# GNN layer kernel: V of the last ten edge columns in the softmax stage, scores and key scattered as rows of their own

## The chip, the cores and the metric

One core of a Trainium2 chip runs the whole program. The metric is the device time of one execution in microseconds (us). Before the change it is 3119.25 us, the median of three runs (3119.15 to 3120.21).

## The reference

There are 50,000 nodes and 12,500 edges, 256 numbers wide, with 4 heads of 64. Cut to what matters (biases, the layer norms and the feed-forward part come after it):

```python
Q = concat(h_n[src], h_e) @ Wq + bq                  # 12500 x 256, inner size 512
K, V = split(concat(h_n[dst], h_e) @ Wkv + bkv)      # 12500 x 256 each
scores = sum_over_head(Q * K) / sqrt(64)             # 12500 x 4
attn = softmax of scores over the edges with the same src
out = segment_sum(attn * V, src) @ Wo + bo           # 50000 x 256
h = layernorm(h_n + out); h = layernorm(h + ffn(h)); result = layernorm(x + h)
```

`ffn` is 256 to 1024 to 256 with GELU. All of it is in float32.

## The kernel before

The program has three stages, one after the other, with a barrier on all engines between them, since each is a block of its own with its own tiles.

**`project_stage` (lines 95 to 879)** works on 98 columns of 128 edges, in 25 groups of J = 4 columns (the last has two). It counts where each edge belongs when the edges are sorted by source (`pos_i`, the place of each edge), and computes Q, K and V of each column. float32 products are made of three float32r products (high by high, high by low, low by high), so a column takes 12 matmuls for Q (`queries`, 256 wide) and 12 for K and V together (`keys_values`, 512 wide, K in the first half), both through `rows_of` (lines 423 to 425). For the next group PE turns the gathered inputs (`turn`, line 410), ACT copies the high part (`high`, line 537) and DVE makes the low part (`low`, line 740) of `in_hi` and `in_lo`, which have two slots by the group's parity. For each column PE also runs three matmuls for the places (`find`, lines 459, 460, 448), with ACT's `seen_hi` and DVE's `seen_lo` before them and DVE's `take` behind. DVE multiplies Q by K (`multiply`, line 748) and sums by head (`scores`, line 829); ACT copies V out (`value_rows`, line 566) and the key (`keys_out`, line 572). A row of an edge in the tile `row` has 261 numbers: V, four scores, the key. POOL issues for group s in this order: eight gathers of inputs for group s + 2 (`gather`, line 357), then four scatters of group s - 1 (`scatter`, line 369), each an indirect DMA that puts 128 rows of 1044 bytes at their sorted places of `edge_rows` in DRAM. The order on PE, ACT and DVE is written out by hand, column by column (lines 496 to 531, 604 to 690, 835 to 879). `p_q` and `p_kv` have two banks each; ACT puts the bias in a bank (`key_value_bias`, line 558) once V of the column two before has been copied out.

**`attend_stage` (lines 882 to 1246)** reads scores and keys back sorted (`sc`, line 975: a strided load of 12,544 pieces of 20 bytes; `prev`, line 976: 127 keys) and makes the softmax on tiles of 98 numbers per partition. This chain goes between DVE, PE and ACT in small steps: DVE's scans, PE's transposes of the ends of each lane (lines 1066 to 1073), ACT's exponentials, and it ends in `share` (line 1209) and `fade`. SP writes them to DRAM and reads them back in another layout (`a_all`, `fade_all`). V is loaded by `load_v` (`vt`, line 971), five groups of 512 KB ahead, the first five right behind `prev`. Then 25 groups follow: POOL multiplies V by the share (`wv`, line 1055), PE turns (line 1082), PE spreads the fades (line 1093), DVE scans (`num`, line 1228), PE projects by Wo (line 1104), DVE adds the bias (`y`), and SP stores `attn_rows`. Between the softmax steps and the first turn PE also runs 32 matmuls one column wide for a bias (line 1111).

**`node_stage` (lines 1249 to the end)** takes the 50,000 nodes in 98 groups through the norms and the feed-forward part. It is not touched.

## Time and profile before

| what | value |
|---|---|
| median of three runs | 3119.25 us |
| the profiled execution: its time / its span | 3118.44 / 3116.5 us |
| project stage | 0 to 587.7 us |
| softmax part, up to the first `wv` | 587.7 to 620.7 us |
| groups of the attend stage | 620.7 to about 757 us |
| node stage | about 757 to 3116.5 us |
| PE / PEld / DVE / ACT / POOL busy, share of the span | 97 / 85 / 75 / 60 / 54 % |
| mean granted clock of PE | 0.985 |

PE is TensorE's matmuls, PEld its weight loads, DVE the vector engine, ACT the scalar engine, POOL GpSimd, SP the engine that issues most DMAs. The shares are of the whole span; the stages that the change touches are a quarter of it, so they are read by stretches and by the timeline. The granted clock is a share of full speed: 1.00 is 2.4 GHz and 0.50 is 1.2 GHz. In the timeline a matmul's time is from its start to its modelled end, longer than the step to the next one, so a rate is read from the starts.

### The profile page before, as it was taken

What the parts mean: (1) busy time and instruction counts of PE and PEld (TensorE: products, weight loads), DVE (VectorE), ACT (ScalarE), POOL (GpSimd) and SP (SyncE); (2) the same over time, 40 slices, a digit from 0 to 9 for tenths busy, and PEclk for the clock granted to TensorE, in tenths of its full rate; (3) what the DMA queues carried; (4) which work ended last, traced back from release to release, by engine and by line L of the source; (5) the groups of instructions that cost most, each with busy time, mean ns of one, the idle gap of its engine ahead of it and who ended that gap; (6) DMA issues with size and microseconds to landing.
All of it is one profiled execution on the core that took longest, in us unless ns stands there. A gap on an engine that the chain in (4) does not pass through costs nothing. (4 is left out here: it accounts for less than half of the span.)

```text
span 3116.5 us, 62144 instructions
## 1 busy us (share of the span) xinstructions
PE 3010.3 (97%) x18935; PEld 2657.7 (85%) x18935; DVE 2323.6 (75%) x6666; ACT 1879.0 (60%) x3458; POOL 1677.4 (54%) x1124
## 2 busy tenths in 40 slices
PE   7999999597999999999999999999999999999996
PEld 5888888475899889899889999999999998998996
DVE  7666666476677777777777777777777777777776
ACT  5555555222566666666666666666666666666665
POOL 4565554134565555556555555655555565565551
PEclk9999999798999999999999999999999999999998
DMA  4433343364121111112111111211111121111111
GB/s 129 143 118 118 116 118 101 74 180 148 27 60 46 46 46 58 46 46 58 45 46 48 56 46 45 59 45 46 50 54 46 45 59 45 46 53 50 46 46 43
DMA packets 154527, 210.08 MB, mean 67 GB/s; under 512 B 63705, under 2 KB 113051, under 8 KB 154421
## 3 DMA queue, kind: packets, MB, share of 16 engines
q1 hardware_dynamic: 121504, 158.55, 17.6%
q0 software_dynamic: 32928, 50.34, 5.6%
q8 instruction: 51, 0.84, 0.1%
q14 instruction: 44, 0.35, 0.0%
HBM read 170.59 MB, written 77.92 MB: 80 GB/s over the span
## 5 line engine op out<-in xcount | busy, mean ns | idle before, releaser
L1495 ACT ACTIVATE p_a<-p_a,b_c 128x512 f32<-128x512 f32 (+1 forms) x784 | 513.0, 654 | 718.6 <-PE p_a L1430 706.3
L1542 DVE TENSOR_TENSOR a_lo<-p_a,a_hi 128x512 fp32r<-128x512 f32 (+1 forms) x784 | 538.3, 687 | 435.0 <-ACT a_hi L1501 412.1
L1444 PE MATMUL p_f<-w_hi,a_hi 128*128 128x256 f32 x3136 | 788.7, 284 | 6.7 <-DVE t_sb L1553 1.0
L1446 PE MATMUL p_f<-w_lo,a_hi 128*128 128x256 f32 x3136 | 781.1, 282 | 0.0
L1379 POOL DMA_INDIRECT z<-attn_rows,slot x392 | 398.3, 1016 | 458.1 <-ACT z L1486 341.1
L1444 PEld LDWEIGHTS p_f<-w_hi,a_hi 128*128 128x128 f32 x3136 | 589.5, 188 | 48.3 <-issue 16.3
L1425 PE MATMUL p_a<-h_hi,w_hi 128*128 128x512 f32 x1568 | 618.8, 395 | 0.7 <-ACT h_hi L1530 0.7
L1426 PE MATMUL p_a<-h_hi,w_lo 128*128 128x512 f32 x1568 | 614.3, 392 | 0.0
L1446 PEld LDWEIGHTS p_f<-w_lo,a_hi 128*128 128x128 f32 x3136 | 588.7, 188 | 28.2
L1389 POOL TENSOR_TENSOR x<-xt,be_r 128x1024 f32<-128x1024 f32 x98 | 235.7, 2406 | 528.3 <-DVE r L1661 528.2
L1501 ACT ACTIVATE a_hi<-p_a 128x512 fp32r<-128x512 f32 (+1 forms) x784 | 468.0, 597 | 71.5
L1449 PE MATMUL p_f<-w_hi,a_lo 128*128 128x256 f32 x3136 | 505.7, 283 | 0.0
L1430 PE MATMUL p_a<-h_lo,w_hi 128*128 128x512 f32 x1568 | 488.2, 392 | 0.0
L1449 PEld LDWEIGHTS p_f<-w_hi,a_lo 128*128 128x128 f32 x3136 | 428.0, 188 | 0.0
L1430 PEld LDWEIGHTS p_a<-h_lo,w_hi 128*128 128x128 f32 x1568 | 294.6, 188 | 68.5
L1425 PEld LDWEIGHTS p_a<-h_hi,w_hi 128*128 128x128 f32 x1568 | 295.8, 189 | 36.4 <-ACT h_hi L1530 1.1
L1426 PEld LDWEIGHTS p_a<-h_hi,w_lo 128*128 128x128 f32 x1568 | 295.1, 188 | 33.5
L1401 POOL TENSOR_TENSOR nh<-nh,b_r 128x1024 f32<-128x1024 f32 x98 | 235.4, 2402 | 7.7
L1398 POOL TENSOR_TENSOR nh<-n,g_r 128x1024 f32<-128x1024 f32 x98 | 237.3, 2422 | 2.5 <-DVE n L1635 2.5
L1408 POOL TENSOR_TENSOR z<-xt,z 128x1024 f32<-128x1024 f32 x96 | 230.6, 2402 | 0.0
L1509 ACT ACTIVATE n<-t_sb,nmr,ya 128x256 f32<-128x256 f32 x392 | 202.7, 590 | 8.8 <-DVE nmr L1625 8.8
L1519 ACT ACTIVATE o<-r,nmr,ya 128x256 f32<-128x256 f32 x392 | 202.8, 590 | 5.0 <-DVE nmr L1625 5.0
(202 smaller groups left out, 4908.6 us busy)
## 6 DMA issues: line engine op xcount, KB each, us to landing
xt<-in_x_dram SPq DMA_DIRECT2D x97, 512.0 KB, 4.2
out_dram<-o SPq DMA_DIRECT2D x97, 512.0 KB, 4.8
got<-in_edge_attr_dram SPq DMA_DIRECT2D x24, 512.0 KB, 3.9
vt<-edge_rows SPq DMA_DIRECT2D x24, 512.0 KB, 5.0
attn_rows<-y SPq DMA_DIRECT2D x24, 512.0 KB, 3.1
z<-attn_rows,slot POOLq DMA_INDIRECT x392, 2.5
key_bc<-key_row SPq DMA_DIRECT2D x24, 256.0 KB, 3.5
high_bc<-high_row SPq DMA_DIRECT2D x24, 128.0 KB, 2.9
```

Of the source, the lines that this page charges most:

```text
L1379: pool.indirect_dma_start(z[0:q, u, j, :], None, attn_rows, bass.IndirectOffsetOnAxis(ap=slot[0:q, u, j:j + 1], axis=0), bounds_check=E_PA ...
L1389: pool.tensor_tensor(x2[0:q, u, :, :], xt[0:q, u, :, :], be2_r[0:q, :].unsqueeze(1).to_broadcast([q, J, D]), ALU.add).then_inc(n_x2, 1)
L1398: pool.tensor_tensor(nh[0:q, 1 - u, :, :], n1[0:q, 1 - u, :, :], g1_r[0:q, :].unsqueeze(1).to_broadcast([q, J, D]), ALU.mult).then_inc(n_g ...
L1425: pe.matmul(p_a[f % RING][:, 0:n], hi, h_hi[:, u, k, 0:n], start=(k == 0), stop=False)
L1426: pe.matmul(p_a[f % RING][:, 0:n], lo, h_hi[:, u, k, 0:n], start=False, stop=False)
L1430: mm = pe.matmul(p_a[f % RING][:, 0:n], w1_hi[:, k, f * P:(f + 1) * P], h_lo[:, u, k, 0:n], start=False, stop=(k == KD - 1))
L1444: pe.matmul(acc, tile, w2_hi[:, f, :], start=(f == 0 and j % 2 == 0), stop=False, skip_group_check=True)
L1446: pe.matmul(acc, tile, w2_lo[:, f, :], start=False, stop=False, skip_group_check=True)
L1449: mm = pe.matmul(p_f[j // 2][0:q, j % 2, :], a_lo[:, s, j * q:(j + 1) * q], w2_hi[:, f, :], start=False, stop=(f == NF - 1), skip_group_ch ...
L1495: act.activation(p_a[s][:, 0:n], p_a[s][:, 0:n], ACT.Gelu, bias=b1_c[:, f:f + 1]).then_inc(n_a32, 1)
L1501: act.activation(a_hi[:, s, 0:n], p_a[s][:, 0:n], ACT.Copy).then_inc(n_ahi, 1)
L1542: dve.tensor_tensor(a_lo[:, s, 0:n], p_a[s][:, 0:n], a_hi[:, s, 0:n].bitcast(F32), ALU.subtract).then_inc(n_alo, 1)
```

## The change

T = 98, so LATE = 22 is the first of the last three groups, and LATE_T = 10 the number of their columns (88 to 97).

- In the project stage `keys_values` of these ten columns makes K alone (256 wide), `key_value_bias` fills only K's half, `value_rows` does nothing for them, and the bank is free once Q by K has been multiplied.
- The inputs of the last three groups stay in tiles that outlive the stage (`Shared`, with Wkv, its bias and `pos_i`); the last group has a tile of its own, `last_in`, where st_q and st_w were.
- Scores and key of each edge go to a tile `score` and by a scatter of their own to `score_rows` (20 bytes a row); `edge_rows` now has rows of 1024 bytes, scattered in the project stage for groups 0 to 21 alone.
- The attend stage loads `sc` from `score_rows`, where each partition's 98 rows are 1960 contiguous bytes, ahead of SP's wait for `t_zero`. PE clears four banks and computes the V of ten columns (12 matmuls each, 256 wide): three ahead of the first transposes, four ahead of those of `end_d`, three ahead of the 32 narrow matmuls. ACT fills the bias, copies V out, and POOL scatters the ten columns.
- SP's first `load_v` waits until all ten have landed, and stands behind the three `put_fade`; the other four stand behind the first `fade_all` load.

```diff
-    edge_rows = nc.dram_tensor("edge_rows", (E_PAD, ROW), F32).ap()
+    edge_rows = nc.dram_tensor("edge_rows", (E_PAD, D), F32).ap()
+    score_rows = nc.dram_tensor("score_rows", (E_PAD, HEADS + 1), F32).ap()
...
             def scatter(g):
                 b = g % KEEP
                 pool.wait_ge(s_posi, g + 1)
-                pool.wait_ge(e_vo, g * J + columns_of(g))
+                if g < LATE:
+                    pool.wait_ge(e_vo, g * J + columns_of(g))
                 pool.wait_ge(e_so, pair_count(g))
                 pool.wait_ge(e_id, g + 1)
                 for j in range(columns_of(g)):
+                    pool.indirect_dma_start(
+                        score_rows, bass.IndirectOffsetOnAxis(ap=pos_i[:, g * J + j:g * J + j + 1], axis=0),
+                        score[:, b, j, :], None).then_inc(e_scat[b], 16)
+                for j in range(columns_of(g) if g < LATE else 0):
                     pool.indirect_dma_start(
...
-                    rows_of(g, j, p_kv[t % 2][:], wkv_hi, wkv_lo, ((2, 4), (3, 5), (0, 2), (1, 3)), e_kv, only)
+                    n = 2 * D if g < LATE else D
+                    rows_of(g, j, p_kv[t % 2][:, 0:n], wkv_hi[:, :, 0:n], wkv_lo[:, :, 0:n], ((2, 4), (3, 5), (0, 2), (1, 3)), e_kv, only)
...
                 if t < T:
-                    if t >= 2:
+                    n = 2 * D if t < LATE * J else D
+                    if t >= 2 and t - 2 < LATE * J:
                         act.wait_ge(e_vo, t - 1)
-                    act.activation(p_kv[t % 2][:], bkv_r[:], ACT.Copy).then_inc(e_bkv, 1)
+                    elif t >= 2:
+                        act.wait_ge(e_qk, t - 1)
+                    act.activation(p_kv[t % 2][:, 0:n], bkv_r[:, 0:n], ACT.Copy).then_inc(e_bkv, 1)
...
+            sp.dma_start(sc[:], score_rows.rearrange("(p t) c -> p t c", t=T)).then_inc(t_sc, 16)
             sp.wait_ge(t_zero, 1)
-            sp.dma_start(sc[:], edge_rows[:, D:ROW].rearrange("(p t) c -> p t c", t=T)).then_inc(t_sc, 16)
...
-            for g in range(AHEAD):
-                load_v(g)
...
             put_fade(2, fade_3, 0, lanes, t_near)
+            sp.wait_ge(l_put, 16 * LATE_T)
+            load_v(0)
             sp.wait_ge(t_near, 48)
             sp.dma_start(fade_all[:, 0:early],
                          fade_rows[:, :, 0:early].rearrange("h c n -> (h c) n")).then_inc(t_fade[0], 16)
+            for g in range(1, AHEAD):
+                load_v(g)
...
+            for i in range(LATE_T):
+                t = LATE * J + i
+                pool.wait_ge(l_row, i + 1)
+                pool.indirect_dma_start(edge_rows,
+                                        bass.IndirectOffsetOnAxis(ap=shared.pos_i[:, t:t + 1], axis=0),
+                                        late_rows[:, i, :], None).then_inc(l_put, 16)
...
+            def late_values(i):
+
+                g, j = LATE + i // J, i % J
+                acc = late_banks[i % 4][:, 0:D]
+                pe.wait_ge(l_bias, i + 1)
+                for k, c in ((2, 4), (3, 5), (0, 2), (1, 3)):
+                    hi, lo = (held(shared, g, c, j * P, (j + 1) * P, low) for low in (False, True))
+                    pe.matmul(acc, hi, shared.wkv_hi[:, k, D:2 * D], start=False, stop=False, skip_group_check=True)
+                    pe.matmul(acc, hi, shared.wkv_lo[:, k, D:2 * D], start=False, stop=False, skip_group_check=True)
+                    mm = pe.matmul(acc, lo, shared.wkv_hi[:, k, D:2 * D], start=False, stop=(k == 1),
+                                   skip_group_check=True)
+                mm.then_inc(l_v, 1)
+
+            for i in range(0, 3):
+                late_values(i)
             pe.wait_ge(t_v, ENDS_M)
             pe.transpose(p_lane[0:HEADS, 0:P], end_p[:], ident[:])
             pe.transpose(p_lane[0:HEADS, P:2 * P], end_m[:], ident[:]).then_inc(t_pe, 1)
             pe.wait_ge(t_v, LANE_M)
             pe.transpose(p_lane[:, 2 * P:2 * P + HEADS], lane_m[:, 0:P], ident[0:HEADS, 0:HEADS]).then_inc(t_pe, 1)
+            for i in range(3, 7):
+                late_values(i)
             pe.wait_ge(t_v, ENDS_D)
...
+            for i in range(7, LATE_T):
+                late_values(i)
             pe.wait_ge(t_w1, 16)
...
+            def late_out(i):
+                act.wait_ge(l_v, i + 1)
+                act.activation(late_rows[:, i, :], p_w[i // KD % 2][i % KD][:, 0:D], ACT.Copy).then_inc(l_row, 1)
+                act.wait_ge(l_row, i + 1)
+                late_bias(i + 4)
+
+            act.wait_ge(l_clear, 1)
+            for i in range(4):
+                late_bias(i)
+            for i in range(0, 3):
+                late_out(i)
             act.wait_ge(t_v, LANE_F)
             act.activation(lane_w[:], lane_f[:], ACT.Exp).then_inc(t_a, 1)
+            for i in range(3, 5):
+                late_out(i)
             act.wait_ge(t_v, FALLS)
             act.activation(decay[:], fall[:], ACT.Exp).then_inc(t_a, 1)
             act.activation(prob[:], rise[:], ACT.Exp).then_inc(t_a, 1)
+            for i in range(5, LATE_T):
+                late_out(i)
```

## Rows read from the trace of the kernel before

**Rows 1.** Windows: us, busy PE, PEld, DVE, ACT, POOL (instructions), granted clock, DMA share, GB/s.
```profile
400.00:500.00 100.00, 100.00 (x615) 83.87 (x614) 66.01 (x193) 53.83 (x133) 54.28 (x56) 1.00 0.38 113
588.00:622.00 34.00, 8.41 (x37) 7.43 (x37) 15.78 (x41) 2.31 (x5) 2.59 (x6) 0.50 0.72 126
```

**Rows 2.** Timeline, PE, last groups: start, us, engine, line, operation, tiles, count.
```profile
523.12 0.34 PE L459 MATMUL p_at<-seen_hi,high_at 128*128 128x391 bf16 x1
...
544.74 0.34 PE L459 MATMUL p_at<-seen_hi,high_at 128*128 128x391 bf16 x1
...
575.85 0.28 PE L423 MATMUL p_q<-wq_hi,in_hi 128*128 128x256 f32 x1
576.21 0.28 PE L423 MATMUL p_q<-wq_hi,in_hi 128*128 128x256 f32 x1
...
577.63 0.39 PE L423 MATMUL p_kv<-wkv_hi,in_hi 128*128 128x512 f32 x1
...
578.33 0.39 PE L423 MATMUL p_kv<-wkv_hi,in_hi 128*128 128x512 f32 x1
...
579.73 0.34 PE L459 MATMUL p_at<-seen_hi,high_at 128*128 128x391 bf16 x1
```

**Rows 3.** Waits, 460 to 560 us: who waited for whom, total us, times, longest.
```profile
DVE seen_lo L798 <- ACT seen_hi L579: 16.0, 19, 0.8
```

**Rows 4.** Timeline, POOL, project stage (in brackets: idle before, and what ended it).
```profile
502.89 0.99 POOL L357 DMA_INDIRECT got<-in_x_dram,src_at  x1 [6.61 <-PE p_t L410]
...
516.92 0.97 POOL L369 DMA_INDIRECT edge_rows<-row,pos_i  x1 [0.30 <-issue]
...
535.92 0.99 POOL L369 DMA_INDIRECT edge_rows<-row,pos_i  x1 [1.84 <-issue]
...
574.98 0.97 POOL L369 DMA_INDIRECT edge_rows<-row,pos_i  x1 [15.52 <-DVE row L829]
...
582.19 0.96 POOL L369 DMA_INDIRECT edge_rows<-row,pos_i  x1 [2.42 <-ACT pos_i L588]
...
587.70 0.18 POOL L1036 MEMSET prev<- 128x98 f32 x1 [3.26 <-POOLq L110]
```

**Rows 5.** Timeline, all engines, from the last V copy to the first turn.
```profile
580.51 0.39 ACT L566 ACTIVATE row<-p_kv 128x256 f32<-128x256 f32 x1 [3.00 <-DVE qk L748]
...
588.59 6.65 SPq L976 DMA_DIRECT2D prev<-edge_rows  x1
...
597.96 0.25 DVE L1149 COPY prev<-sc 128x97 f32<-128x97 f32 x1 [16.29 <-DMA prev<-edge_rows]
...
600.88 0.37 PE L1066 MATMUL p_fd<-ident,end_p 128*4 128x128 f32 x1 [20.48 <-DVE end_m L1164]
...
602.28 0.27 PE L1069 MATMUL p_fd<-ident,lane_m 4*128 4x4 f32 x1 [0.81 <-DVE lane_m L1170]
...
608.40 0.37 PE L1071 MATMUL p_fd<-ident,end_d 128*4 128x128 f32 x1 [5.86 <-DVE end_d L1194]
...
609.47 6.99 PE L1111 MATMUL p_y<-be_c,w_sb 128*128 128x1 f32 x32
...
617.48 2.25 SPq L987 DMA_DIRECT2D fade_rows<-fade  x2
...
620.66 3.76 POOL L1055 TENSOR_TENSOR wv<-vt,a_all 128x1024 f32<-128x1024 f32 x2 [31.27 <-DMA a_all<-share_rows]
...
622.61 1.97 PE L1082 MATMUL p_w<-ident,wv 128*128 128x128 f32 x8 [6.15 <-POOL wv L1055]
```

**Rows 6.** Windows around the fall and the rise of the granted clock.
```profile
582.00:583.00 1.00, 0.00 (x0) 0.00 (x0) 0.00 (x0) 0.00 (x0) 0.81 (x1) 1.00 0.00 0
584.00:585.00 1.00, 0.00 (x0) 0.00 (x0) 0.00 (x0) 0.00 (x0) 0.43 (x1) 0.50 0.05 17
...
630.00:632.00 2.00, 2.00 (x6) 1.61 (x6) 1.10 (x1) 0.00 (x0) 0.00 (x0) 0.56 0.00 0
```

**Rows 7.** DMA issues, 0 to 900 us: count, KB each, median us from issue to landing.
```profile
got<-in_edge_attr_dram SPq DMA_DIRECT2D x24, 512.0 KB, 3.9
vt<-edge_rows SPq DMA_DIRECT2D x24, 512.0 KB, 5.0
...
edge_rows<-row,pos_i POOLq DMA_INDIRECT x98, 2.5
```

More of the change, by code:

```diff
@@ L44 @@
 KEEP = 3
+LATE = NGE - 3
+LATE_T = T - LATE * J
 GN = J * P
@@ L62, in columns_of, with held @@
     return min(J, T - g * J)
+Shared = namedtuple("Shared", "in_hi in_lo wkv_hi wkv_lo last_in bkv_r pos_i")
+def held(shared, g, c, lo, hi, low):
+    if g == NGE - 1:
+        at = (NC if low else 0) * 2 * P + c * 2 * P
+        return shared.last_in[:, at + lo:at + hi]
+    return (shared.in_lo if low else shared.in_hi)[:, g % 2, c, lo:hi]
 FirstGroups = namedtuple("FirstGroups", "g1_r be1_r b2_r slot xt z n_slot n_x n_z n_vec n_c2")
@@ L91, in build, with held_sb @@
         be2_r = sb("be2_r", [P, D])
-        project_stage(nc, x, src, dst, edge_attr, wq, bq, wkv, bkv, wo, w1, w2,
-                      ((b1_c, b1), (g1_c, ln1_g), (be1_c, ln1_b)),
-                      ((bo_r, bo), (g2_r, ln2_g), (be2_r, ln2_b)),
-                      wts, wo_sb, ident, b1_c, g1_c, be1_c, key_row, high_row, place_of_node, edge_rows)
+        with ExitStack() as late:
+            def held_sb(name, shape, dt=F32R):
+                return late.enter_context(nc.sbuf_tensor(name, shape, dt))
+            tiles = [held_sb("in_hi", [P, 2, NC, GE]), held_sb("in_lo", [P, 2, NC, GE]),
+                     held_sb("wkv_hi", [P, 2 * KD, 2 * D]), held_sb("wkv_lo", [P, 2 * KD, 2 * D])]
+            rows_tiles = [held_sb("bkv_r", [P, 2 * D], F32), held_sb("pos_i", [P, T], I32)]
+            with nc.sbuf_tensor("st_q", [P, 2 * KD, D], F32) as st_q, nc.sbuf_tensor("st_w", [P, 4 * 2 * D], F32) as st_w:
+                pass
+            shared = Shared(*tiles, held_sb("last_in", [P, 2 * NC * 2 * P]), *rows_tiles)
+            project_stage(nc, x, src, dst, edge_attr, wq, bq, wkv, bkv, wo, w1, w2,
+                          ((b1_c, b1), (g1_c, ln1_g), (be1_c, ln1_b)),
+                          ((bo_r, bo), (g2_r, ln2_g), (be2_r, ln2_b)),
+                          wts, wo_sb, ident, b1_c, g1_c, be1_c, key_row, high_row, place_of_node, edge_rows, score_rows, shared, st_q, st_w)
         first = FirstGroups(*(sb(name, shape, dt) for name, shape, dt in (
@@ L170, in project_stage @@
         pos = sb("pos", [P, T])
-        pos_i = sb("pos_i", [P, T], I32)
         got = sb("got", [P, 2, 3, J, D])
-        in_hi = sb("in_hi", [P, 2, NC, GE], F32R)
-        in_lo = sb("in_lo", [P, 2, NC, GE], F32R)
         q_sb = sb("q_sb", [P, 2, D])
         qk = sb("qk", [P, J, D])
-        row = sb("row", [P, KEEP, J, ROW])
+        row = sb("row", [P, KEEP, J, D])
+        score = sb("score", [P, KEEP, J, HEADS + 1])
         p_t = [pb(f"p_t{i}") for i in range(2)]
@@ L259, in scat_count @@
         def scat_count(g):
-            return sum(16 * columns_of(i) for i in range(g % KEEP, g + 1, KEEP))
+            return sum((2 if i < LATE else 1) * 16 * columns_of(i) for i in range(g % KEEP, g + 1, KEEP))
         def pair_count(g):
@@ L565, in value_rows @@
                     act.wait_ge(e_scat[b], scat_count(g - KEEP))
-                act.activation(row[:, b, j, 0:D], p_kv[t % 2][:, D:2 * D], ACT.Copy).then_inc(e_vo, 1)
+                act.activation(row[:, b, j, :], p_kv[t % 2][:, D:2 * D], ACT.Copy).then_inc(e_vo, 1)
             def keys_out(g):
@@ L571, in keys_out @@
                     act.wait_ge(e_scat[b], scat_count(g - KEEP))
-                act.activation(row[:, b, 0:n, D + HEADS:ROW], key_c[:, g * J:g * J + n].unsqueeze(2),
+                act.activation(score[:, b, 0:n, HEADS:HEADS + 1], key_c[:, g * J:g * J + n].unsqueeze(2),
                                ACT.Copy).then_inc(e_id, 1)
@@ L828, in scores @@
                     dve.wait_ge(e_scat[b], scat_count(g - KEEP))
-                dve.tensor_reduce(row[:, b, 2 * i:2 * i + w, D:D + HEADS],
+                dve.tensor_reduce(score[:, b, 2 * i:2 * i + w, 0:HEADS],
                                   qk[:, 2 * i:2 * i + w, :].rearrange("p j (h d) -> p j h d", d=HD),
@@ L893, in sem @@
             return ctx.enter_context(nc.semaphore(name))
+        vt = sb("vt", [P, AHEAD, J, D])
+        fade_sb = sb("fade_sb", [P, 2, KD, GE])
+        wv = sb("wv", [P, 2, J, D])
+        num = sb("num", [P, 2, KD, GE])
+        y = sb("y", [P, 2, J, D])
+        fade_all = sb("fade_all", [HEADS * PIECES, E_PAD], BF16)
+        late_rows = sb("late_rows", [P, LATE_T, D])
         sc = sb("sc", [P, T, HEADS + 1])
@@ L948, in attend_stage @@
         t_near = sem("t_near")
+        l_clear = sem("l_clear")
+        l_bias = sem("l_bias")
+        l_v = sem("l_v")
+        l_row = sem("l_row")
+        l_put = sem("l_put")
         g_v = [sem(f"g_v{i}") for i in range(AHEAD)]
@@ L1064, in _ @@
         def _(pe):
+            late_banks = [p_w[u][m] for u in range(2) for m in range(KD)]
+            for bank in late_banks:
+                mm = pe.matmul(bank[:, 0:P], ident[:], ident[:], start=True, stop=True)
+                mm = pe.matmul(bank[:, P:2 * P], ident[:], ident[:], start=False, stop=True, skip_group_check=True)
+            mm.then_inc(l_clear, 1)
+            def late_values(i):
[3 more added lines that the diff above has]
+                for k, c in ((2, 4), (3, 5), (0, 2), (1, 3)):
+                    hi, lo = (held(shared, g, c, j * P, (j + 1) * P, low) for low in (False, True))
+                    pe.matmul(acc, hi, shared.wkv_hi[:, k, D:2 * D], start=False, stop=False, skip_group_check=True)
[5 more added lines that the diff above has]
+                late_values(i)
             pe.wait_ge(t_v, ENDS_M)
```

46 lines of the change are left out of this document (22 added, 24 removed).

## The prediction, on record before the result

> **What bounds the kernel now.** I read the busy shares of the page first (PE 97%), then the windows by stage, because the change touches only the first 620 us. In the project stage PE is busy 100 of 100 us at clock 1.00, DVE 66, ACT 54 and POOL 54 [rows 1]: PE's instruction stream sets the pace there, 21.62 us for four columns (544.74 - 523.12) [rows 2]. From 588 to 622 us no engine is full: PE works 8.4 of 34 us at clock 0.50 and DVE 15.8 [rows 1]. What sets this part is read from the timeline, as a chain of small steps: the loads of `sc` and `prev`, DVE's first step at 597.96, PE's transposes at 600.88, 602.28 and 608.40, the shares written and read back, and POOL's first `wv` at 620.66 [rows 5]. I count this part from T, the stage's first instruction at 587.70 [rows 4]; the first `wv` is at T + 32.96. Node stage and the steady groups of the attend stage stay as they are, so the result is the shift of the project stage's end plus the shift of the first `wv` against T.
>
> **1. Narrow K for ten columns.** Three matmuls 512 wide take 578.33 - 577.63 = 0.70 us, three 256 wide 576.21 - 575.85 = 0.36 us, both at full clock [rows 2]. A column has four such triples, so it loses 4 x 0.34 = 1.36 us of PE and ten columns 13.6 us. Does another engine then set the pace? A column's period goes from 21.62 / 4 = 5.41 to 4.05 us. DVE works 66.01 us in 100, so 3.57 us a column [rows 1], and waits 0.84 us (16.0 / 19) for `seen_hi` in each [rows 3]; part of that wait is ACT's V copy of 0.39 us [rows 5] which goes for these columns, so 3.57 + 0.45 = 4.02 us are needed in the first late group, which is a tie. In the last two groups the low parts to be made are half as wide or none, and DVE has room. ACT has 2.9 us of work a column, less the V copy. I take a loss of 0.6 us; bounds 0 and 4 x (0.84 + 3.57 - 4.05) + 1 = 2.4 us. PE's end comes 13.0 us earlier (11.2 to 13.6).
>
> **2. 98 more scatters on POOL.** Each indirect DMA takes POOL about 0.98 us plus 0.30 us of issue. Twelve of a group run from 502.89 to 516.92 + 0.97 = 15.0 us, and POOL then waits 6.61 us for PE's turns [rows 4]. Sixteen take 15.0 + 4 x 1.28 = 20.1 of 21.62 us: hidden, with 1.5 us left. This is the cover that may be gone; its price is in the rivals. Should the 20-byte rows be cheaper to issue than those of 1044 bytes, nothing is gained either, since POOL is not what PE waits for. The gathers stand ahead of the new scatters in each group, so PE's inputs come at the same time. At the tail, the last four score scatters of group 23 begin at 574.98 and the last group's are released 7.2 us later, at 582.19 [rows 4]; with some 1.8 narrower columns between them that is 4.8 us, less than 4 x 1.28 = 5.1, so the end waits 0.3 us more (0 to 1). From the last scatter's release to T it takes 5.5 us (587.70 - 582.19) [rows 4], half of it the landing (2.5 us [rows 7]); smaller rows may save some tenths, a slower write may cost as much; I take nothing (bounds -0.5 and +1). T comes 13.0 - 0.3 = 12.7 us earlier (9.5 to 14).
>
> **3. `sc` contiguous.** Now `prev`'s issue alone takes 6.65 us on SP, as its queue is full of the 12,544 pieces of `sc`, and DVE starts at T + 10.26 [rows 5]. With 128 pieces of 1960 bytes, SP is through both issues by T + 1.2, and 245 KB should land in the 3.9 us of a 512 KB load [rows 7] or less; I take DVE's start at T + 4.6 (3.7 to 10.3, the upper end being no change). PE's first transposes come 2.92 us later (600.88 - 597.96) [rows 5], so they could run at T + 7.5.
>
> **4. V of ten columns on PE in between.** PE ends its project work some 7.5 us before T (579.73 + 0.5 against 587.70 [rows 2, 4]), and in the kernel before it was at clock 1.00 at 582 to 583 and at 0.50 at 584 to 585, where it had nothing to do [rows 6]. So it starts here at 0.50. It started work at 622.61 [rows 5] and 630 to 632 still shows 0.56 [rows 6]; I put the rise here too at some 8 us after the start. Eight clearing matmuls: 0.25 us each by 1.97 / 8 [rows 5] up to 0.43; I take 0.43, so T + 0.3 + 3.4 = 3.7, with ACT's bias T + 4.2. At half clock a 256-wide matmul is put at 2 x 0.12 = 0.24 us: 19 until T + 8.7, the other 17 of the first three columns at 0.12, 2.0 us. End T + 10.7 against the 7.5 at which the transposes could run. From 600.88 to 602.28 is 1.4 us, plus 0.3 for the last transpose: four columns from T + 12.4, 48 x 0.12 = 5.8 us, end T + 18.2. The chain needs 608.40 - 602.28 = 6.12 us for its own part, also T + 18.2, and ACT, which has two late copies and biases (4 x 0.39) queued ahead of `decay`, adds 0.5: T + 18.7. Three more columns end at 18.7 + 1.2 + 4.3 = T + 24.2. The 32 narrow matmuls come behind (7 us at half clock [rows 5]) and are done by T + 31, before the first turn.
>
> **5. V's way to `wv`.** ACT copies the tenth column by T + 24.7, POOL's DMA takes 1.3 us to issue and 2.5 to land: T + 28. SP comes to this wait behind the fades, 617.48 + 2.25 = 619.73 [rows 5], which is 11.33 us after 608.40, so at T + 30.0: the wait is over by then. `load_v(0)` goes out and lands 3.9 to 5.0 us later [rows 7]: T + 34 to 35; `a_all`, now the last to come for `wv`, is there by T + 31. I take the first `wv` at T + 34.2, 1.2 us later than now. Bounds: full clock from the start and a 3.1 us landing give T + 30; `sc` no faster and a slow landing T + 37.5. What is queued behind SP's new wait is `fade_all` (needed after the first turn, ready) and the four other `load_v`, 0.5 us of issue each; the second `wv` starts 1.9 us behind the first (3.76 / 2 [rows 5]) and its V has just landed. The rest of the fades leave 2 to 3 us later but are needed from group 6. PE idles again before the first turn, so it begins at 0.50 as before: no gain.
>
> **Sum.** 12.7 - 1.2 = 11.5 us less. The profiled execution took 3118.44 us, 1.94 over its span and 0.8 below the median of the runs shown; 3119.25 - 11.5 = 3107.8 us. About 0.2% (6.2 us) is what a measurement of this kernel can tell from no change.
>
> **Rivals.** *The clock stays low in the softmax part.* The 34 us of [rows 1] had 0.50 throughout, with 7 us of narrow matmuls in a row that did not raise it. Against it: here PE works nearly without pause and wide. All at 0.24 us: first three columns end at T + 12.8, the next four at 14.5 + 11.5 = T + 26, the last three at T + 36, V landed T + 40, `load_v` T + 44: 11 us later than now instead of 1.2. The gain would be 12.7 - 11 = 1.7 us: 3117.5, no change.
>
> *DVE sets the pace of the late columns* and keeps them at 4.7 us or more through waits between engines that the tie in part 1 leaves out. For it: 66% busy and in-order queues. Against it: the order by hand makes `seen_lo` a column ahead, so PE stalls only once DVE is 1 to 2 us behind. Then some 7 of the 13.6 us come through: 3114.
>
> *POOL sets the pace of the project stage*, the rival on the other side. The trace has one issue gap of 1.84 us instead of 0.30 (535.92 [rows 4]), so a scatter can take 2.83 us from start to start. POOL is the bound as soon as a score scatter takes over 1.28 + 1.5 / 4 = 1.65 us, and over some 20 groups the gain of 11.5 us is gone at 1.65 + 11.5 / 80 = 1.8 us. At 2.83 us it would be 4 x 1.18 = 4.7 us a group, 94 us in all, and the kernel at 3202. Against it: all others of its kind take 1.25 to 1.35 us, and their cost does not look like one of bytes, as gathers of 1024 and scatters of 1044 bytes take the same. The Trainium skill (DMA: Bandwidth & Descriptors, Specifications) says that below 512 B the DMA engines do a read-modify-write, which speaks against rows of 20 bytes; by it each of the new rows reads before it writes. No trace here shows such a write by POOL; if it filled the queue, it would be this rival, and if it only lengthened the landing, the 1 us at the end of part 2.
>
> **Chances.** Forecast 0.74 (its own range 3103.5 to 3112), low clock 0.10, DVE's pace 0.08, POOL's pace 0.06, rest 0.02. The range reaches to the DVE case and up to the low-clock case: 3103.5 to 3116.5. Faster by over 0.2% (below 3113.0): the forecast nearly whole and a part of the DVE case, 0.74. Slower: POOL's pace, 0.06. Within 0.2%: 0.20.
>
> **What would show it.** Step 1: the places' matmuls of the last groups stand 4.1, 3.8 and 3.4 us apart, and T is near 575. Step 2: POOL's idle time before the gathers is near 1.5 us, not 0.3, and the period is still 21.6 us. Step 3: DVE's first step is at T + 4 to 5. Step 4: the first transposes wait for PE's own queue, and the clock is 1.00 before T + 12. Step 5: the first `wv` at T + 34 is released by the load of `vt`, no longer by `a_all`. The prediction is wrong if the period grows, if the clock stays at 0.50 to T + 30, or if `wv` starts after T + 38.

## The result and the profile after

The kernel after takes 3100.74 us (median; 3099.97 to 3101.78), the kernel before, timed beside it, 3119.73 us. The ratio is 0.9934 (95% interval 0.9918 to 0.995): 19 us faster where 11.5 were forecast, and below the range of 3103.5 to 3116.5 us. A second timing of the same kernel, `ref_after` below, gave 3099.97 us and 0.9934 (0.992 to 0.9947). Runs named with no ratio below are single executions, whose whole times differ by several us for the same kernel, so only their stretches are used.

The profiled execution took 3100.67 us (span 3098.9, granted clock 0.987). These are the windows of it that answer to [rows 1], with one of 5 us ahead of the softmax part and three around the clock's rise.

```profile
400.00:500.00 100.00, 100.00 (x622) 84.40 (x621) 66.22 (x189) 53.27 (x129) 73.32 (x75) 1.00 0.38 115
565.00:570.00 5.00, 0.00 (x0) 0.00 (x0) 0.00 (x0) 0.00 (x0) 1.48 (x2) 0.50 0.01 1
570.00:575.00 5.00, 3.46 (x16) 3.49 (x16) 0.24 (x2) 0.00 (x0) 1.55 (x6) 0.50 0.32 63
575.00:576.00 1.00, 0.52 (x4) 0.23 (x4) 0.93 (x5) 0.67 (x3) 0.00 (x0) 0.90 0.60 242
576.00:580.00 4.00, 4.00 (x35) 4.00 (x35) 1.57 (x7) 2.18 (x7) 1.38 (x2) 1.00 0.53 217
571.00:605.00 34.00, 24.14 (x173) 23.05 (x173) 16.05 (x41) 9.60 (x25) 11.72 (x17) 0.80 0.39 119
```

PE is still full in the project stage and POOL went from 54 to 73 us in 100. The first window also holds the surprise: 622 matmuls in 100 us where the kernel before made 615. The softmax part has PE busy 24 of 34 us instead of 8.4.

The timeline of PE, project stage, shows the size of it. `p_seen` is the third of the three matmuls that end a column; four columns apart is one group. The last one, at 562.21, is column 97, so the one at 524.50 is column 87, and the ten late columns are those behind it.

```profile
503.11 0.33 PE L472 MATMUL p_seen<-one_low,one_high 128*128 128x391 bf16 x1
...
523.93 0.39 PE L448 MATMUL p_kv<-wkv_hi,in_lo 128*128 128x512 f32 x1
...
524.50 0.33 PE L472 MATMUL p_seen<-one_low,one_high 128*128 128x391 bf16 x1
...
526.47 0.36 PE L446 MATMUL p_kv<-wkv_hi,in_hi 128*128 128x256 f32 x1
...
528.32 0.33 PE L472 MATMUL p_seen<-one_low,one_high 128*128 128x391 bf16 x1
...
562.21 0.33 PE L472 MATMUL p_seen<-one_low,one_high 128*128 128x391 bf16 x1
```

A group of full width takes 524.50 - 503.11 = 21.39 us; in [rows 2] it took 21.62. The `p_kv` matmuls are 512 wide up to 524.50 and 256 wide behind it. The first late column takes 528.32 - 524.50 = 3.82 us and all ten 562.21 - 524.50 = 37.71, in the three groups 4.03, 3.71 and 3.39 us a column (forecast 4.1, 3.8 and 3.4). In the kernel before, the same ten take 51.43 us:

```profile
528.65 0.33 PE L448 MATMUL p_seen<-one_low,one_high 128*128 128x391 bf16 x1
...
580.08 0.33 PE L448 MATMUL p_seen<-one_low,one_high 128*128 128x391 bf16 x1
```

POOL, from the timeline: before a group's gathers, at the last scatters, and at the first instruction of the attend stage (T, now 571.50), for [rows 4].

```profile
499.03 0.99 POOL L376 DMA_INDIRECT got<-in_x_dram,src_at  x1 [1.13 <-PE p_t L434]
...
559.45 0.96 POOL L389 DMA_INDIRECT score_rows<-score,pos_i  x1 [10.02 <-issue]
...
565.82 0.96 POOL L389 DMA_INDIRECT score_rows<-score,pos_i  x1 [0.31 <-issue]
571.50 0.18 POOL L1076 MEMSET prev<- 128x98 f32 x1 [4.72 <-POOLq L133]
```

The idle time before the gathers is 1.13 us, where 1.5 were forecast for the old period of 21.62. A scatter of 20-byte rows takes POOL 0.97 + 0.30 us, as one of 1044 bytes did. The last line is the second surprise: from the last scatter's end to T it was 3.26 us, now it is 4.72.

The softmax part up to the first turn, all engines, for [rows 5].

```profile
571.50 0.32 SPq L1012 DMA_DIRECT2D sc<-score_rows  x1
571.87 0.28 SPq L1014 DMA_DIRECT2D prev<-score_rows  x1
574.76 0.25 DVE L1241 COPY prev<-sc 128x97 f32<-128x97 f32 x1 [10.95 <-DMA prev<-score_rows]
577.47 0.17 DVE L1256 COPY end_m<-top 128x4 f32<-128x4 f32 x1
580.18 0.27 PE L1133 MATMUL p_fd<-ident,end_p 128*4 128x128 f32 x1
587.92 0.27 PE L1140 MATMUL p_fd<-ident,end_d 128*4 128x128 f32 x1 [0.37 <-DVE end_d L1286]
594.17 1.08 POOL L1091 DMA_INDIRECT edge_rows<-late_rows,pos_i  x1 [0.46 <-ACT late_rows L1205]
596.88 2.45 SPq L1023 DMA_DIRECT2D fade_rows<-fade  x2
599.37 0.43 SPq L1009 DMA_DIRECT2D vt<-edge_rows  x1
604.65 3.76 POOL L1101 TENSOR_TENSOR wv<-vt,a_all 128x1024 f32<-128x1024 f32 x2 [9.40 <-DMA vt<-edge_rows]
```

`prev` is issued in 0.28 instead of 6.65 us and DVE starts at T + 3.26 instead of T + 10.26. The first transposes stand at T + 8.68 without a wait in brackets: `end_m` was ready at T + 6.1, so they waited in PE's own queue. `wv` starts at T + 33.15, released by the load of `vt`.

From the same views of both kernels the span's 17.6 us divide as follows (the first places' matmul, which starts at 63.21 before and 64.10 after, is the zero of the second and third line).

| part | before | after | difference |
|---|---|---|---|
| start to the first places' matmul | 63.21 | 64.10 | +0.9 |
| from there to PE's last `p_seen` | 516.87 | 498.11 | -18.8 |
| from there to T | 7.62 | 9.29 | +1.7 |
| T to the first `wv` | 32.96 | 33.15 | +0.2 |
| first `wv` to PE's first matmul of the node stage | 150.65 | 149.33 | -1.3 |
| from there to the end | 2345.2 | 2344.9 | -0.3 |

### The profile page after: what moved, and what is told of

It is laid out like the page before. It is cut to its first block and busy times, and to the rows that moved or that the text cites. A ratio compares the mean times of both kernels' runs of the same rounds, so it can differ in the third digit from the quotient of the medians.

```text
span 3098.9 us, 62522 instructions
## 1 busy us (share of the span) xinstructions
PE 3009.5 (97%) x19071; PEld 2668.3 (86%) x19071; DVE 2323.8 (75%) x6666; ACT 1880.2 (61%) x3468; POOL 1773.9 (57%) x1222
```

## The experiments

Below, "PE's stretch" is the second line of the table, "end wait" the time from the end of the project stage's last scatter to T, and `wv` the first of them, counted from T.

**Parts of the change alone.**

`e1_place`: the kernel before, with the order of the tiles changed and no instruction else.

```diff
+        in_hi, in_lo = sb("in_hi", ...), sb("in_lo", ...)
+        wts["kv"] = (sb("wkv_hi", ...), sb("wkv_lo", ...))
+        bkv_r, pos_i, st_q, st_w = ...
+        wts["q"] = (sb("wq_hi", ...), sb("wq_lo", ...))
```

> The kernel before with one thing of the change: in_hi, in_lo, wkv_hi, wkv_lo, bkv_r, pos_i, st_q and st_w stand at the head of the project stage's tiles, in the order of the changed kernel; no instruction differs. Theory (place): the group period in the project stage fell from 21.62 to 21.39 us because PE reads its operands from other addresses, so the period is 21.39 us here too and T (the attend stage's first instruction) is 4 to 5 us earlier, near 583. Rival (traffic): it fell because of the shorter rows or their scatters, so the period stays 21.62 us and T stays at 587.7.

Measured: ratio 0.9986 (0.9977 to 0.9995). The period is 21.39 us, PE's stretch 512.42: 4.45 us shorter. This part of the 18.8 has nothing to do with V or with the scatters.

`e2_split`: scores and key scattered on their own and `sc` contiguous, tiles and V as before.

```diff
-        row = sb("row", [P, KEEP, J, ROW])
+        row = sb("row", [P, KEEP, J, D])
+        score = sb("score", [P, KEEP, J, HEADS + 1])
```

> The kernel before with one thing of the change: scores and key scattered as rows of 20 bytes of their own, sc and prev read from them; V of all columns in the project stage, tiles where they were, V's scatters the last of each group. Theory (place): period 21.62 us; rival (traffic): 21.39 us. Landing: if 20-byte rows are what lengthened the way from the last scatter to T (3.27 us before, 4.72 us after, counted from the last scatter's end), the score scatters end 2.5 us before the V ones here and it is back at 3.3 us; if it is something of the late columns the same holds; if it stays at 4.7 us although V rows go last, the count of scatters or the queue is the cause. The tail has two more scatters than before, 2.5 us. DVE's first step is at T + 3.3 instead of T + 10.3, and the first wv at T + 26 instead of T + 33, so the kernel is 4 to 6 us faster than before.

Measured: ratio 0.9995 (0.9986 to 1.0004), nothing gained where 4 to 6 us were expected. Period 21.61 us. The first `wv` comes at T + 26.05, 6.9 us earlier, but T itself stands 531.49 us behind the first places' matmul instead of 524.49: 7.0 later. Its POOL timeline shows why.

```profile
579.00 0.97 POOL L371 DMA_INDIRECT score_rows<-score,pos_i  x1 [0.31 <-issue]
580.27 0.97 POOL L375 DMA_INDIRECT edge_rows<-row,pos_i  x1 [0.30 <-issue]
...
589.18 0.97 POOL L375 DMA_INDIRECT edge_rows<-row,pos_i  x1 [0.30 <-issue]
595.69 0.18 POOL L1042 MEMSET prev<- 128x98 f32 x1 [5.54 <-POOLq L111]
```

The last two groups need twelve scatters in a row, and the last ends 4.7 us later than before, counted from the first places' matmul (590.15 - 64.20 against 584.43 - 63.21); the end wait adds 2.3. So the contiguous `sc` pays only together with the late V, which takes V's scatters off this tail.

`e5_fullkv`: the kernel after, with K and V of all columns still made 512 wide in the project stage; V's half is not used for the last ten.

```diff
-                    n = 2 * D if g < LATE else D
+                    n = 2 * D
```

> The changed kernel, but K and V of the last ten columns are both computed (512 wide) in the project stage; the V computed there is not used, V still comes from the softmax stage. Theory (PE sets the pace of the late columns): the 13.8 us between the places' matmuls of the last ten columns come back, T is 13 to 14 us later than in the changed kernel (585), the rest is unchanged, 3114 us. Rival (DVE's pace): less than 8 us come back.

Measured: 3114.62 us, ratio 0.997 (0.9959 to 0.9982). In its timeline the first places' matmul stands at 62.84, and these are the `p_seen` of columns 87 and 97:

```profile
523.27 0.33 PE L472 MATMUL p_seen<-one_low,one_high 128*128 128x391 bf16 x1
...
574.21 0.33 PE L472 MATMUL p_seen<-one_low,one_high 128*128 128x391 bf16 x1
```

PE's stretch is 511.37, so narrow K is worth 13.26 us. The ten columns take 50.94 us here and 37.71 in the kernel after, 1.32 us a column less where 1.36 were forecast; in the kernel after PE waits for no other engine in these ten columns, so nothing was lost to DVE.

**A wait that the new scatters took away.** PE's stretch of `e5_fullkv` is 1.05 us under that of `e1_place` (511.37 against 512.42). It is one group: columns 24 to 27 take 22.63 us in `e1_place` and 21.44 in `e5_fullkv`; in the kernel before they take 22.44, where all other groups from column 4 to 91 take 21.61 or 21.62. In the kernel before, POOL makes the low part of the last weights (`w_lo`) in this group. A DVE step that takes 0.35 us elsewhere takes 2.62 while `w_lo` runs, and PE has its one wait between 100 and 575 us. The lines are from the timelines of POOL and DVE and from PE's waits:

```profile
192.88 4.62 POOL L376 TENSOR_TENSOR w_lo<-st_w,w_hi 128x2048 fp32r<-128x2048 f32 x1
```

```profile
195.03 2.62 DVE L791 SCALAR_TENSOR_TENSOR junk_d<-key_bc,key_c,below 128x128 bf16<-128x128 f32 x1
```

```profile
PE p_t L410 <- DVE in_lo L740: 0.6, 1, 0.6
```

In the kernel after, four more scatters stand ahead of `w_lo`, so it runs 4.3 us later, counted from the first places' matmul. It then meets another DVE step, which is longer too, but PE does not wait for it:

```profile
198.10 4.62 POOL L400 TENSOR_TENSOR w_lo<-st_w,w_hi 128x2048 fp32r<-128x2048 f32 x1
```

```profile
200.36 2.52 DVE L819 TENSOR_SCALAR high_at<-high_bc,iota_p 128x512 bf16<-128x512 bf16 x1
```

Three runs further down separate it, with all tiles where the kernel before has them: with second scatters in all of groups 0 to 21 (`e10_twice`) or in 0 to 10 alone (`e13_half`) the group takes 21.6 us and PE's stretch 516.04, and with them in 11 to 21 alone (`e15_half_b`) 22.44 and 516.88, as before. Why the two engines' steps get in each other's way is not shown.

`e6_thin`: the kernel after with three of the 12 matmuls of each late column; V of the last ten columns is not computed in full.

```diff
-                for k, c in ((2, 4), (3, 5), (0, 2), (1, 3)):
+                for k, c in ((1, 3),):
```

> The changed kernel with nine of the twelve matmuls of each late V column left out (the last triple stays), so V of these columns is incomplete. Theory: late V holds the softmax chain only ahead of the first transposes (they ran at T + 8.7 where DVE was ready at T + 6.2), so the first wv is 2 to 3 us earlier, at T + 30.5, unless the clock, which would now stay at 0.50 with less work, takes some of it back. Rival: V's own way through the scatters and load_v sets the first wv; since it is ready far earlier too, the first wv would then come at the time of a_all, T + 29 or earlier.

Measured: 3099.12 us, ratio 0.9919 (0.9904 to 0.9934), with `ref_after` at 0.9934 (0.992 to 0.9947). First transposes at T + 6.12, those of `end_d` at T + 13.57, `wv` at T + 29.77 instead of 32.3 to 33.15. Making V late costs this part 2.5 to 3.4 us, and 2.6 of them (8.69 against 6.12, DVE being ready then) stand ahead of the first transposes. The whole time does not tell these 2 to 3 us apart (the intervals overlap); the timeline does.

`e3_row64`: the kernel after with score rows 64 bytes apart, of which `sc` reads 20.

```diff
-    score_rows = nc.dram_tensor("score_rows", (E_PAD, HEADS + 1), F32).ap()
+    score_rows = nc.dram_tensor("score_rows", (E_PAD, WIDE), F32).ap()
```

> The changed kernel with rows of 64 bytes instead of 20 in score_rows (16 numbers, of which 11 are zeros), so sc is again read as 12,544 pieces of 20 bytes. Two questions. Stage end: POOL's drain ended 4.5 us after its last scatter in all kernels whose last scatters are score rows, 3.0 us where they are rows of 1044 bytes. If short rows are the cause, it shrinks towards 3.0 us with 64 bytes or stays near 4.5 us if 64 is still short; if it is the number of scatters issued, it stays at 4.5 us exactly. Late V with a slow sc: DVE's first step is again at T + 10.3, the first transposes at T + 13.2, so PE's three columns are hidden whole, and the first wv is 13.2 - 8.7 = 4.5 us later than in the changed kernel, T + 37.6; the kernel is 4 to 5 us slower than the changed one. Rival: late V's own way sets the first wv, and it comes with less than 3 us of delay.

Measured: 3107.46 us, ratio 0.9957 (0.9942 to 0.9972), 7.5 us over `ref_after`. The timeline of SP and of DVE:

```profile
572.31 6.50 SPq L1021 DMA_DIRECT2D prev<-score_rows  x1
...
582.09 0.25 DVE L1248 COPY prev<-sc 128x97 f32<-128x97 f32 x1 [18.17 <-DMA prev<-score_rows]
```

`prev`'s issue takes 6.50 us again, DVE starts at T + 10.47, `wv` at T + 39.15, 6.0 to 6.8 us later than in the kernel after, where 4.5 were expected. DVE starts 7.2 us later and the first transposes 4.7 (T + 13.39), since the three late columns are now hidden, as expected. The rest is PE's clock: PE stands still for 4.6 us ahead of them, and the four late columns behind them run at the lower level.

```profile
586.00:588.00 2.00, 1.79 (x8) 1.77 (x9) 1.90 (x8) 0.31 (x1) 0.00 (x0) 0.50 0.00 0
588.00:592.00 4.00, 4.00 (x21) 4.00 (x20) 1.87 (x4) 0.84 (x3) 0.97 (x1) 0.50 0.08 33
```

```profile
595.02 0.27 PE L1147 MATMUL p_fd<-ident,end_d 128*4 128x128 f32 x1
```

From `lane_m`'s transpose to those of `end_d` it is 8.8 us here and 6.5 in the kernel after, and these stand in PE's own queue. So of the price of 12,544 pieces with V late, 2.3 us are the clock's. PE's stretch (498.10) and the end wait (4.72) are those of the kernel after, so neither comes from the size of a scattered row.

**The load of the first V.**

`ref_after` is the kernel after, unchanged, timed beside the next two.

> The changed kernel again, beside the kernel before, to have its ratio closer than from the first runs and to stand beside the three others of this group. All theories: 0.9935 to 0.9945 of the kernel before, 17 to 20 us less.

`e4_actload`: ACT issues the first load of V behind the late copies, so it does not stand behind SP's stores of fades; SP's wait for the late scatters moves behind `fade_all`.

```diff
+            act.wait_ge(l_put, 16 * LATE_T)
+            act.dma_start(vt[:, 0, :, :], ...).then_inc(g_v[0], 16)
```

> The changed kernel, but the load of V's first group is issued by ACT behind fade_2, after all ten late columns have landed; SP's wait for them stands behind fade_all. Theory (queue): in the changed kernel the ten columns had landed by about T + 26.5, and V's first load stood behind SP's three fades until T + 27.9 and landed only at T + 33.1, so from ACT it goes out at T + 26.5 and lands by T + 31.5: the first wv is 1.5 to 2.5 us earlier and the kernel 1.5 to 2.5 us faster. Rival: the landing is limited by what the DMA engines hold then (fades in small pieces), so it lands at T + 33 whatever queue it is in, and nothing changes.

`e9_244`: the same, with the late columns in batches of 2, 4 and 4 instead of 3, 4 and 3.

> The kernel with V's first load on ACT's queue, and late V in portions of two, four and four columns instead of three, four and three. Theory (PE's own queue holds the chain): the first transposes ran at T + 8.7 behind three columns where DVE was ready at T + 6.2; with two columns they run at T + 7.3, shares are 1.4 us earlier; V of the tenth column is made up to 1.4 us earlier or at the same time, so the first wv is up to 1.4 us earlier than with 3, 4, 3. Rival: V's landing sets the first wv, and it is unchanged.

Measured: 3101.46 us, ratio 0.9938 (0.9924 to 0.9951), and 3100.66, 0.9932 (0.9919 to 0.9946): no difference from `ref_after` (3099.97), where 1.5 to 2.5 us were expected of the first. The first `wv` did come earlier, at T + 30.97 and T + 30.34 against T + 33.15, and T + 32.31 in `ref_after`. (With two columns ahead of them, the first transposes of `e9_244` stand at T + 8.0, where 7.3 were expected.) POOL's timeline of the kernel after (which has its first pair of `wv` above) and, behind it, of `e4_actload`:

```profile
608.73 1.90 POOL L1101 TENSOR_TENSOR wv<-vt,a_all 128x1024 f32<-128x1024 f32 x1 [0.32 <-PE p_w L1151]
```

```profile
602.77 1.90 POOL L1100 TENSOR_TENSOR wv<-vt,a_all 128x1024 f32<-128x1024 f32 x1 [7.28 <-DMA a_all<-share_rows]
607.34 3.76 POOL L1100 TENSOR_TENSOR wv<-vt,a_all 128x1024 f32<-128x1024 f32 x2 [2.67 <-DMA vt<-edge_rows]
```

In `e4_actload` the second `wv` waits for its own V: 607.34 is T + 35.5, where the second of the kernel after starts at 604.65 + 3.76 / 2, T + 35.0 (T + 34.6 in `ref_after`). The gain of 1.3 to 2.2 us has become a wait one step on.

**Which tile's place shortens the period.** All are the kernel before with tiles declared in another order, but for `e12_kvfront`, which is the kernel after.

```text
 e7_inputs   in_hi, in_lo first; weights behind them; the rest as before
 e8_kvfirst  wkv ahead of wq; inputs at the end as before
 e11_swap    inputs first, weights where the inputs were, at the end
 e12_kvfront wkv first, inputs behind it (kernel after)
 e14_back    weights at the end, directly ahead of the inputs
```

> The kernel before, with the tiles in_hi and in_lo declared ahead of the edge weights instead of behind all others; nothing else. Theory (where the inputs lie sets the gap between a matmul and the one behind it that brings in new inputs): the period is 21.39 us as in e1_place, the hi-to-lo gap of p_kv 0.245 us, project stage's PE end 4.4 us earlier, execution near 3118.4 - 4 = 3114. Rival (it is the order of the weights, or the small tiles): period 21.62, gap 0.250, no change.

> The kernel before, with the key and value weights declared ahead of the query weights (8 KB apart in address); the inputs where they were. Theory of the inputs' place: period 21.62 us and gaps as before (0.250, 0.233, 0.236, 0.1445), execution as before. Rival (the weights' place counts): period 21.39 us.

> The kernel before, with in_hi and in_lo declared where the edge weights stood and the edge weights where the inputs stood, so that their places are exchanged and their distance is about the same. If the inputs' own low place is what counts: period 21.39 us. If the distance between inputs and weights counts (near is good): period 21.62 us or more, since they are as far apart as before. If the weights have to be low: longer than 21.62.

> The kernel after, with the two kinds of kept tiles in the other order: wkv_hi and wkv_lo first, in_hi and in_lo behind them (16 KB further on). If the shorter gaps come from the inputs lying near the front, whatever stands before them: period 21.39 us and the gap hi to lo of p_kv 0.245, execution as after. If they come from the inputs standing at this very place or ahead of the weights they meet: period 21.6 us, PE's end 4.4 us later, execution 3105.

> The kernel before, with the edge weights declared behind all small tiles, directly ahead of in_hi and in_lo: inputs and weights are neighbours, both at the far end. If what shortens the gaps is that inputs and weights lie near each other: period 21.39 us, hi-to-lo gap 0.245, PE's end 4.4 us earlier. If both have to lie near the front: period 21.6 us or more and no gain, as in e11_swap.

Measured, one execution of each. The gaps are means over some 290 matmuls of 100 to 480 us, from the start of the first of a triple (hi by w_hi) of `p_kv` to that of the second.

| kernel | inputs and weights | gap, us | PE's stretch, us |
|---|---|---|---|
| before | far apart | 0.2500 | 516.87 |
| `e2_split` | far apart | 0.2497 | 516.06 |
| `e8_kvfirst` | far apart | 0.2499 | 516.87 |
| `e11_swap` | exchanged, far apart | 0.2481 | 516.26 |
| `e1_place` | neighbours, front | 0.2453 | 512.42 |
| `e7_inputs` | neighbours, front | 0.2457 | 513.24 |
| `e14_back` | neighbours, end | 0.2449 | 512.28 |
| after | neighbours, front | 0.2447 | 498.11 |
| `e12_kvfront` | neighbours, front | 0.2449 | 498.14 |

This decides between "near the front" and "near each other". `e14_back` has the inputs where the kernel before has them and still gets the short gap; `e11_swap` has them at the front, far from the weights, and gets 0.2481, little of it. The PE timeline of `e14_back`, two columns that are one group apart, gives a period of 21.41 us:

```profile
503.09 0.33 PE L448 MATMUL p_seen<-one_low,one_high 128*128 128x391 bf16 x1
...
524.50 0.33 PE L448 MATMUL p_seen<-one_low,one_high 128*128 128x391 bf16 x1
```

PE's lines over 100 to 480 us, by shape, of the kernel before and then of `e14_back` (count, busy us, mean ns of one, idle us before):

```profile
L423 PE MATMUL p_kv<-wkv_hi,in_hi 128*128 128x512 f32 x281 | 115.6, 412 | 0.0
```

```profile
L423 PE MATMUL p_kv<-wkv_hi,in_hi 128*128 128x512 f32 x283 | 115.1, 407 | 0.0
```

The 5 ns of each are visible even here, and the last column, the idle time before these matmuls, is 0.0 in both: no wait for another engine has gone, each step of PE's own stream is shorter. The wait of columns 24 to 27 is in these stretches too, with 0.8 us in the kernel before and 1.2 in `e1_place`, so the other groups of `e1_place` gained 4.45 + 0.4, some 4.8 us. The whole times of the single executions are 3117.53 us (`e7_inputs`), 3121.87 (`e8_kvfirst`) and 3122.88 (`e11_swap`) beside 3124.83 of the kernel before, and 3103.11 (`e12_kvfront`) and 3114.59 (`e14_back`) beside 3126.33. Why nearness matters is not shown by any of these runs.

**The end wait.** `e10_twice` is the kernel before plus a second scatter, into a tensor that nothing reads, for each column of groups 0 to 21; `e13_half` has it for groups 0 to 10 and `e15_half_b` for 11 to 21.

```diff
+                for j in range(columns_of(g) if g < NGE - 3 else 0):
+                    pool.indirect_dma_start(
+                        score_rows, bass.IndirectOffsetOnAxis(ap=pos_i[:, g * J + j:g * J + j + 1], axis=0),
+                        row[:, b, j, D:ROW], None).then_inc(e_scat[b], 16)
```

> The kernel before (V for all columns in the project stage, rows of 1044 bytes, strided sc), plus one more scatter for each of the 88 columns of the first 22 groups: score and key into a tensor of their own that nothing reads. POOL so issues 382 indirect DMAs as in the kernel after (294 before), its last groups are exactly those of the kernel before. Theory (the time from the last scatter's end to the stage's end grows with the number of indirect DMAs issued): 4.7 us instead of 3.27, T - find0 524.5 + 1.4 = 525.9, execution near 3120. Rival (it comes from how the last groups are made up): 3.27 us and no change. Also POOL's period: hidden as in the kernel after, 21.62 us for four columns.

> As e10_twice, but with the second scatter only for the 44 columns of the first 11 groups: 338 indirect DMAs on POOL (294 in the kernel before, 382 in e10_twice). If the time from the last scatter's end to the stage's end grows evenly with the number issued: 3.27 + 44 x (4.72 - 3.27) / 88 = 4.0 us. If there is a step between, or only DMAs issued late in the stage count: 3.3 or 4.7 us.

> As e13_half, with the second scatter for the 44 columns of groups 11 to 21 instead of 0 to 10: again 338 indirect DMAs on POOL. If the wait at the stage's end is set by how many were issued (294: 3.1 to 3.3 us, 338: 6.68, 382: 4.72, 392: 5.54): 6.68 us. If it is set by when they were issued: near 4.72 us, as in e10_twice, whose last eleven doubled groups are the same.

Measured, one execution of each: POOL's first instruction of the attend stage in `e10_twice`, `e13_half` and `e15_half_b`.

```profile
589.25 0.18 POOL L1041 MEMSET prev<- 128x98 f32 x1 [4.72 <-POOLq L111]
```

```profile
593.75 0.18 POOL L1041 MEMSET prev<- 128x98 f32 x1 [6.68 <-POOLq L111]
```

```profile
592.49 0.18 POOL L1041 MEMSET prev<- 128x98 f32 x1 [7.34 <-POOLq L111]
```

With 294 indirect DMAs in the stage (before, `e1_place`, `e7_inputs`, `e8_kvfirst`, `e11_swap`, `e14_back`) the wait is 3.1 to 3.4 us; with 382 (after and all its variants, and `e10_twice`, whose last three groups are those of the kernel before) it is 4.71 to 4.73; with 338, early or late, 6.7 and 7.3; with 392 (`e2_split`) 5.54. So `e10_twice` shows that the additional scatters alone bring the 1.45 us, with the tail of the kernel before, and `e3_row64` that 64 bytes a row instead of 20 change nothing. But the wait does not grow with the number: both kernels with half of the additional scatters have the longest one, where 3.3, 4.0 or 4.7 us were expected of the first and 6.68 or 4.72 of the second. They differ by 0.66 us, so the number is not all of it. What in the queue makes it so stays open. The whole times are 3118.76 us (`e10_twice`, beside 3124.83 of the kernel before), 3128.64 and 3126.27 (beside 3126.33). The event lines of the stage's end, in the kernel after (length in ns as shortest/median/longest, then the first and the last start in us), say whose wait it is:

```profile
L133 POOLq DRAIN  x1: 6997/6997/6997, 564.3 to 564.3; - x1
L133 SPq DRAIN  x1: 7/7/7, 568.2 to 568.2; - x1
```

SP, which waits until the last scatter has landed, is through at 568.2; POOL's drain ends at 564.3 + 7.0 = 571.3, and T follows. In the kernel before the two ended 0.9 us apart (SP 586.5, POOL 582.2 + 5.23 = 587.4).

`e10_twice` also repeats part 2 of the prediction by itself: sixteen DMAs a group under the old period, with the forecast 1.5 us left.

```profile
481.37 0.99 POOL L358 DMA_INDIRECT got<-in_x_dram,src_at  x1 [1.53 <-PE p_t L415]
```

## Why the prediction was off

The direction held. The groups of the project stage ahead of the late ones, which the prediction took as unchanged, did change, and of its terms the stage's end, the clock's rise and the landing of V were mis-sized.

- **"The period is still 21.6 us" (step 2 of what would show it): failed, -4.45 us.** The sum gives PE's end the gain of the ten late columns alone, and puts all groups ahead of them at nothing. The diff moves tiles, and I costed only instructions. The period fell from 21.62 to 21.39 us with inputs and key/value weights as neighbours (`e1_place`, `e14_back`). This is most of the miss.
- **A wait taken away, -1.05 us: not in the sum either.** Part 2 says of the scatters that nothing is gained by them. They moved POOL's `w_lo` away from a DVE step that PE waited for in columns 24 to 27 (`e13_half` against `e15_half_b`).
- **Narrow K, -13.0: mis-sized a little.** Narrow K alone measured 13.26 (`e5_fullkv`). The loss of 0.6 us to DVE did not come. The three make the 18.8.
- **Hidden scatters: right.** 1.53 us of slack under the old period, 1.13 under the new one, and the period did not grow. POOL's pace is refuted. The 20-byte rows land in 2.1 us (median), where the rows of 1044 bytes took 2.5 [rows 7]; the V rows, now issued behind them, take 3.6. These are the DMA issues of the kernel after.

```profile
score_rows<-score,pos_i POOLq DMA_INDIRECT x98, 2.1
edge_rows<-row,pos_i POOLq DMA_INDIRECT x88, 3.6
```

  The Trainium skill (DMA: Bandwidth & Descriptors, Specifications) says that transfers below 512 B are done as read-modify-write. In these traces the 20-byte scatters lengthened neither POOL's issue nor their own landing. Whether the later landing of the V rows comes from it is not shown; `e10_twice`, with 20-byte scatters too, has 3.5 us.
- **Tail: the first half held, the second was mis-sized.** From PE's end to T it was +1.67. Of these 0.2 are the scatters, put at 0.3. The way from the last scatter to T was put at nothing, with bounds of -0.5 and +1, and measured +1.45: I read half of the way as the landing of the last scatters, and what ends it is POOL's drain.
- **`sc`, T + 4.6: right in kind, measured T + 3.26.** `e2_split` puts 6.9 us of `wv` on it with V as before; with V late, `e3_row64` gives 6.0 to 6.8, of which 2.3 are the clock's.
- **PE's clock, rise some 8 us after the start: mis-sized.** PE starts at 571.54 and the windows show 0.50 to 575, 0.90 in the next microsecond and 1.00 from 576: about 4 us. So the transposes came at T + 8.68 instead of T + 10.7 to 12, and those of `end_d` at T + 16.42 instead of T + 18.7. The low-clock rival is refuted for this stretch; the first turn starts at 0.50 again, as was said (606.61 us, and 0.50 up to 616).
- **First `wv`, T + 34.2: measured T + 33.15 (32.3 in `ref_after`, `e12_kvfront` and `e5_fullkv`).** The releaser is the load of `vt`, as forecast. Of the 2.3 us gained by the clock 2.1 reached the issue of this load, at T + 27.87 (599.37) instead of T + 30.0; but from issue to `wv` it then took 5.3 us (4.7 in `ref_after`) where 4.2 were forecast.
- **First `wv` to node stage: -1.3 us in this pair.** The same code gives 149.3 to 152.4 us in this stretch (after, `e12_kvfront`), so it is no effect of the change.

By terms, in the profiled pair: -4.45 (place), -1.05 (the wait), -13.26 (narrow K), +1.7 (tail), +0.2 (`wv`) make -16.9, against the sum of -11.5; the time to the first places' matmul (+0.9; it starts at 64.10 and 65.70 in two profiles of the same kernel), the attend groups (-1.3) and the rest (-0.3) bring it to the 17.6 measured. The range was also narrower than its own parts: T 14 us earlier with `wv` at T + 30 would be 17 us, 3102.3, and the range ends at 3103.5.

## What to carry to other kernels

A diff that moves tiles changes more than it computes: where PE has no wait, compare the starts of the same matmuls in both traces before crediting any instruction, and test the order of the declarations by itself. Compare group by group: a single group can hold a wait that a mean hides, and new work on an engine with room can move its old work on to or away from another's. Where a step lies on a tail (V's scatters, the stage's end), splitting it costs there what it brings elsewhere, until the other half leaves the tail too. A load brought forward helps only as far as the next load of the same kind.

## What the runs showed of the hardware that was not expected

- The gap between matmuls without any wait depends on whether the stationary inputs and the moving weights are neighbours in SBUF: 0.2500 against 0.2449 us for the 512-wide ones that bring in new inputs, in the other steps of the triple up to 0.2333 against 0.2294, and `p_q` 0.1445 against 0.1429. With the two exchanged and still far apart it was 0.2481. The mechanism is open.
- With POOL's drain at its end, the next stage starts 3.1 to 7.3 us after POOL's last indirect DMA. The wait changes with the indirect DMAs issued in the stage, but does not grow with their number (294: 3.1 to 3.4; 338: 6.7 and 7.3; 382: 4.7; 392: 5.5).
- While POOL ran one tensor-tensor step of 4.62 us (`w_lo`), a DVE step of 0.35 us took 2.62 in the kernel before and 2.99 in `e1_place`, and another of 0.35 us took 2.52 in the kernel after.
- PE's granted clock rose about 4 us after PE went back to work at T, from 0.50 over 0.90 to 1.00. Behind the first turn it took longer in both kernels: in the one before PE starts at 622.61 and 630 to 632 still shows 0.56 [rows 5, 6]. What makes the difference is not shown.
- Indirect scatters of 20 and 1044 bytes a row cost POOL the same 0.97 + 0.30 us.
